# First phase: row sums of four tiles of 16 on TensorE, a third fold on GpSimd; TensorE's second-phase loop written out

### What is the reference?

```python
mean = x.mean(axis=(0, 2, 3)); var = x.var(axis=(0, 2, 3))
x_norm = (x - mean) * rsqrt(var + EPS) * bn_w + bn_b
# _zpool: max and mean over axis 1;  _gate: sigmoid of a 7x7 convolution of both (2 channels to 1)
o1 = gate over (C, W), pooled over H  * x_norm
o2 = gate over (H, C), pooled over W  * x_norm
o3 = gate over (H, W), pooled over C  * x_norm
out = x + gamma * (o1 + o2 + o3) / 3
```

### What does the change do?

In the first phase tiles 1, 5, 9 and 13 no longer go through GpSimd and VectorE for their row sums: TensorE transposes every eighth pixel of them and adds up (16 more turns for a tile), ScalarE copies the partial sums out, and four matmuls with a mask sum the eight slices of each row. Of the other 12 tiles all are folded twice, and every second one a third time. The mean of a channel comes from the column sums, which GpSimd adds over images. In the second phase the turns of `gate_h` are issued ahead of the waits for the stack, the sigmoids and the stack's copies stand in other steps, the last S convolution stands ahead of the pooling, and TensorE's loop over images is written out.

```diff
-    IDENTS = 10
+    IDENTS = 11
+    GROUP = (1, 5, 9, 13)
+    FOLDED = [k for k in range(TILES) if k not in GROUP]
+    GROUPED = UNITS // len(GROUP)
+    WIDE = TPX // P
+    SLICES = P // ROWS
+    MASK_AT = (TILES - 1) * ROWS
...
-    SPLIT_AT, SIGMOID, PICK_AT, STACK = after_turn(3), after_turn(4), after_turn(4), after_turn(6)
-    LEAVE_S, FIRST_S = after_turn(5), {t + 6 + part: part for t, part in TURN.items()}
+    SPLIT_AT, SIGMOID, PICK_AT = after_turn(3), after_turn(5), after_turn(4)
+    STACK, STACK_OLD, STACK_NEW = after_turn(6), after_turn(7), after_turn(8)
+    LEAVE_S, FIRST_S = after_turn(4), {t + (7 if part == LOW else 5): part for t, part in TURN.items()}
...
+        grouped = normed[:, 0, 1, :].rearrange("p (t c) -> p t c", c=C)
+        h_total = normed[:, 1, 1, TPX - C:TPX]
...
                     sp.wait_ge(max_step, halves_done)
-                    sp.wait_ge(fold_ready, halves_done)
+                    if k in GROUP:
+                        sp.wait_ge(w_grouped, halves_done)
+                    else:
+                        sp.wait_ge(fold_ready, halves_done)
                     sp.wait_ge(h_summed, halves_done)
...
+            def add_h(n):
+
+                pool.wait_ge(pools_out, n + 1)
+                pool.wait_ge(h_added, n + 1)
+                pool.tensor_tensor(h_total, h_total, pools[:, 0, :], ALU.add).then_inc(h_added, 1)
...
-                for k in range(TILES):
-                    b = k % 2
-                    if first and k == 3:
+                for i, k in enumerate(FOLDED):
+                    b = i % 2
+                    if first and i == 2:
+                        make_mask()
+                    if first and i == 3:
                         make_lines()
-                    if first and k == 4:
+                    if first and i == 4:
                         pickers()
+                    if not first and i == 2:
+                        add_h(n - 1)
                     pool.wait_ge(loaded[k], 16 * (n + 1))
-                    if not (first and k < 2):
-                        pool.wait_ge(fold_used, tile(n, k) - 1)
+                    if not (first and i < 2):
+                        pool.wait_ge(fold_used, folds(n, i) - 1)
                     px = image[:, k].rearrange("p f (r w) -> p f r w", w=W)
                     pool.tensor_tensor(folded[:, b], px[:, :, :, 0:W // 2], px[:, :, :, W // 2:W],
-                                       ALU.add).then_inc(fold_ready, 2)
-                    if quartered(k):
-                        pool.wait_ge(fold_ready, tile(n, k + 1) * 2)
-                        pool.tensor_tensor(folded2[:, b], folded[:, b, :, :, 0:W // 4],
-                                           folded[:, b, :, :, W // 4:W // 2], ALU.add).then_inc(fold2_ready, 1)
+                                       ALU.add).then_inc(fold_ready, 2 * HALVES if k - 1 in GROUP else HALVES)
+                    pool.wait_ge(fold_ready, tile(n, k + 1) * HALVES)
+                    pool.tensor_tensor(folded2[:, b], folded[:, b, :, :, 0:W // 4],
+                                       folded[:, b, :, :, W // 4:W // 2], ALU.add).then_inc(fold2_ready, 1)
+                    if third(i):
+                        pool.wait_ge(fold2_ready, folds(n, i + 1))
+                        pool.tensor_tensor(folded2[:, b, :, :, 0:W // 8], folded2[:, b, :, :, 0:W // 8],
+                                           folded2[:, b, :, :, W // 8:W // 4], ALU.add).then_inc(fold3_ready, 1)
 
             sweep1(0, True)
             with pool.Fori(1, N) as n:
                 sweep1(n)
+            add_h(N - 1)
...
-                        if not first and k == 0 and f == 0:
-                            act.wait_ge(totalled, n)
                         act.activation(square_junk, image[:, k, f, :], ACT.Square, bias=col(SHIFT, f),
                                        accum_out=squares[:, n, k, f:f + 1]).then_inc(squared, 1)
+                    if k in (GROUP[1] + 2, GROUP[3] + 2):
+                        half = int(k > GROUP[2])
+                        act.wait_ge(w_grouped, GROUPED * (n * len(GROUP) + 2 * half + 2))
+                        act.activation(grouped[:, 2 * half:2 * half + 2].rearrange("p t c -> p (t c)"),
+                                       turn_ps[:, half, :], ACT.Identity).then_inc(grouped_out, 1)
                 act.wait_ge(h_maxed, n + 1)
                 for f in range(HALVES):
                     last = act.activation(hmax[:, f], hmax_raw[:, f], ACT.Identity, scale=col(SIGN, f))
                 last.then_inc(pools_ready, 1)
-                act.wait_ge(fold_used, tile(n, TILES))
-                act.wait_ge(squared, tile(n, TILES) * HALVES)
-                for f in range(HALVES):
-                    last = act.activation(square_junk[:, f * H:(f + 1) * H], wsum[:, f, :], ACT.Identity,
-                                          accum_out=totals[:, n, f:f + 1])
-                last.then_inc(totalled, 1)
                 act.wait_ge(pools_turned, n + 1)
                 if not first:
                     act.wait_ge(pools_kept, 16 * n)
+                    act.wait_ge(h_added, n + 1)
...
+                    if goes(SIGMOID, s, fill, last):
+                        sigmoids(gate_image(j, SIGMOID[s]), SIGMOID[s], fill)
                     if goes(STACK, s, fill, last):
                         stack_first(gate_image(j, STACK[s]), STACK[s], fill or (first and STACK[s] == LOW))
                     if not fill:
                         scale(j, s // HALVES, s % HALVES, first, last)
                     if goes(TURNED, s, fill, last):
                         take_pools(gate_image(j, TURNED[s]), TURNED[s], fill)
-                    if goes(SIGMOID, s, fill, last):
-                        sigmoids(gate_image(j, SIGMOID[s]), SIGMOID[s], fill)
-                    if goes(STACK, s, fill, last):
-                        stack_rest(gate_image(j, STACK[s]), STACK[s])
+                    if goes(STACK_OLD, s, fill, last):
+                        stack_old(STACK_OLD[s])
+                    if goes(STACK_NEW, s, fill, last):
+                        stack_new(STACK_NEW[s], slice(2, PICKS))
...
-                        dve.wait_ge(totalled, n)
-                    if quartered(k):
-                        dve.wait_ge(fold2_ready, n * QUARTERED + quarters_before(k) + 1)
-                        sums = folded2[:, k % 2]
-                    else:
-                        dve.wait_ge(fold_ready, tile(n, k + 1) * 2)
-                        sums = folded[:, k % 2]
-                    dve.tensor_reduce(wsum[:, :, k * ROWS:(k + 1) * ROWS], sums, AX.X, ALU.add
-                                      ).then_inc(fold_used, 1)
+                    if k not in GROUP:
+                        i = FOLDED.index(k)
+                        if third(i):
+                            dve.wait_ge(fold3_ready, thirds(n, i) + 1)
+                        else:
+                            dve.wait_ge(fold2_ready, folds(n, i + 1))
+                        dve.tensor_reduce(wsum[:, :, k * ROWS:(k + 1) * ROWS],
+                                          folded2[:, i % 2, :, :, 0:W // 8 if third(i) else W // 4], AX.X, ALU.add
+                                          ).then_inc(fold_used, 1)
...
+                    if k in GROUP:
+                        group_w(n, k, first)
+                if first:
+                    pe.wait_ge(masked, 3)
+                for t, k in enumerate(GROUP):
+                    pe.wait_ge(grouped_out, 2 * n + t // 2 + 1)
+                    pe.matmul(csum_ps[:, C:2 * C], row_mask[:, MASK_AT - k * ROWS:MASK_AT - k * ROWS + P], grouped[:, t],
+                              start=t == 0, stop=False, skip_group_check=True)
                 pe.wait_ge(pools_ready, n + 1)
-                pe.wait_ge(fold_used, tile(n, TILES))
+                pe.wait_ge(fold_used, folds(n + 1, 0))
                 for f in range(HALVES):
-                    turn(csum_ps[:, f * P:(f + 1) * P], hmax[:, f])
+                    turn(csum_ps[:, f * P:(f + 1) * P], hmax[:, f], start=False)
                 for f in range(HALVES):
-                    last = turn(csum_ps[:, C + f * P:C + (f + 1) * P], wsum[:, f])
+                    last = turn(csum_ps[:, C + f * P:C + (f + 1) * P], wsum[:, f], start=False)
                 last.then_inc(pools_turned, 1)
+
+            def group_w(n, k, first=False):
+
+                t = GROUP.index(k)
+                if not first and t % 2 == 0:
+                    pe.wait_ge(grouped_out, 2 * (n - 1) + t // 2 + 1)
+                    pe.wait_ge(bands_ready, FLIPS)
+                for f in range(HALVES):
+                    at = t % 2 * C + f * P
+                    for w in range(WIDE):
+                        last = turn(turn_ps[:, t // 2, at:at + P], image[:, k, f, w::WIDE],
+                                    start=t % 2 == 0 and f == 0 and w == 0, stop=w == WIDE - 1)
+                last.then_inc(w_grouped, GROUPED)
 
...
```

(80 more changed lines are left out.)

### Where does the old version spend its time?

One profiled execution on the slowest core, in us unless ns is written; L12 is line 12 of the kernel. 1 busy time (PEld: TensorE's weight loads), 2 busy tenths in 40 slices (PEclk: granted clock), 3 DMA queues, 4 the chain that ended last, 5 costly groups with the idle time before them and its releaser, 6 DMA issues.

```text
span 2748.7 us, 55718 instructions
## 1 busy us (share of the span) xinstructions
PE 1909.1 (69%) x18900; PEld 1266.6 (46%) x18900; DVE 2614.1 (95%) x1887; ACT 2016.3 (73%) x2495; POOL 2186.1 (80%) x1207
## 2 busy tenths in 40 slices
PE   4665466456645777778777787777767777777774
PEld 4665466456645544434444444433434444444431
DVE  7999999999998999999999999999999999999997
ACT  5788778878877577777777777777777777777774
POOL 8999999999997576776767767677676776767767
PEclk8788778778876677766767667676776667766665
DMA  9999989989991089898988999898898998988985
GB/s 336 410 373 333 317 301 330 331 305 312 333 322 44 16 302 302 298 304 304 307 297 298 306 304 309 289 303 296 306 303 296 306 302 299 314 292 298 307 284 213
DMA packets 250052, 811.11 MB, mean 295 GB/s; under 512 B 47866, under 2 KB 53284, under 8 KB 249892
## 3 DMA queue, kind: packets, MB, share of 16 engines
q1 hardware_dynamic: 246488, 802.33, 84.4%
q10 hardware_dynamic: 3404, 6.30, 0.6%
HBM read 532.19 MB, written 276.34 MB: 294 GB/s over the span
## 4 chain that ended last, share of the span: by engine, by line
POOL 44%; issue 29%; DVE 13%; PE 9%; ACT 2%; POOLq 1%; DMA 1%; DVEq 0%; ACTq 0%; SPq 0%
POOL image L468 23%; POOL scaled L428 15%; DVE scaled L794 5%; PE conv_ps L899 4%; POOL cmax_b L432 3%; DVE cmax_b L777 3%; DVE wmax L767 2%; PE csum_ps L890 1%; DVE normed L712 1%; PE gates_ps L1007 1%; PE turn_ps L828 1%; DVE gates_ps L692 1%; POOL z_h L444 1%; PE csum_ps L828 1%; POOL gate_ws L459 1%
## 5 line engine op out<-in xcount | busy, mean ns | idle before, releaser
L468 POOL TENSOR_TENSOR image<-image,scaled 128x1024 f32<-128x1024 f32 x499 | 1177.4, 2362 | 453.4 <-DVE scaled L794 453.2
L613 ACT ACTIVATE scaled<-image,small 128x1024 f32<-128x1024 f32 x502 | 622.4, 1240 | 378.9 <-POOL image L468 378.6
L794 DVE TENSOR_TENSOR scaled<-gates_ps,scaled 128x1024 f32<-128x1024 f32 x502 | 603.3, 1202 | 76.6 <-PE gates_ps L828 36.9
L559 ACT ACTIVATE normed<-image,small 128x1024 f32<-128x1024 f32 x512 | 628.9, 1231 | 25.9 <-DVE cmax_b L777 15.3
L518 ACT ACTIVATE normed<-image,small 128x1024 f32<-128x1024 f32 x512 | 589.2, 1151 | 77.5 <-issue 16.6
L428 POOL TENSOR_TENSOR scaled<-image 128x1024 f32<-128x1024 f32 x256 | 604.2, 2371 | 8.1 <-DVE wmax L705 4.3
L692 DVE SCALAR_TENSOR_TENSOR gates_ps<-image,small,gates_ps 128x1024 f32<-128x1024 f32 x480 | 592.8, 1280 | 0.0
L777 DVE TRANSPOSE_TENSOR_REDUCE cmax_b<-normed 128x64 f32<-128x2048 f32 x256 | 588.8, 2300 | 0.0
L767 DVE TENSOR_REDUCE wmax<-normed 128x16 f32<-128x2048 f32 x256 | 580.1, 2266 | 5.4 <-ACT normed L559 5.3
L890 PE MATMUL csum_ps<-normed,mean_strip 128*32 128x128 f32 x8192 | 445.3, 353 | 125.4 <-ACT normed L559 100.7
L1007 PE MATMUL gates_ps<-pix,gw_stack 54*128 54x512 bf16 (+2 forms) x1024 | 429.4, 505 | 119.0 <-DVE scaled L794 91.5
(11 more groups left out here) (100 smaller groups left out, 1315.2 us busy)
## 6 DMA issues: line engine op xcount, KB each, us to landing
image<-in_x SPq DMA_DIRECT2D x256, 1024.0 KB, 7.5
out<-image SPq DMA_DIRECT2D x512, 512.0 KB, 4.2
image<-in_x SPq DMA_DIRECT2D x480, 512.0 KB, 5.0
kept_pools<-pools ACTq DMA_DIRECT2D x16, 384.0 KB, 2.3
pools<-kept_pools SPq DMA_DIRECT2D x16, 384.0 KB, 4.6
pix<-via_s SPq DMA_DIRECT2D x240, 12.0 KB
bands<-via_lines SPq DMA_DIRECT2D x1, 2688.0 KB, 12.8
via_s<-ws_parts SPq DMA_DIRECT2D x64, 24.0 KB, 4.0
```

The costliest lines, as they stand in the source:

```text
L468: pool.tensor_tensor(image[:, r, f, :], image[:, r, f, :], scaled_unit(s, last), ALU.add).then_inc(added, 1)
L559: act.activation(normed[:, k % 2, f, :], image[:, k, f, :], ACT.Identity, scale=col(A, f), bias=col(D, f)).then_inc(normed_ready, 1)
L613: act.activation(scaled_unit(s, last), image[:, r, f, :], ACT.Identity, scale=col(A3, f), bias=col(D3, f)).then_inc(scaled_ready, 1)
L794: dve.tensor_tensor(unit_px, gates_ps[:, f, :], unit_px, ALU.mult).then_inc(gated, 1)
```

### What were the times without the change?

| what | value |
|---|---|
| median of 3 runs | 2752.39 us (2747.55 to 3003.61) |
| profiled execution, its own time | 2750.43 us |
| its span | 2748.7 us |
| busy share of the span | VectorE 95%, GpSimd 80%, ScalarE 73%, TensorE 69% |
| VectorE busy from 170 to 880 us (first phase) | 690.8 us of 710 |
| GpSimd busy from 170 to 880 us | 692.1 us of 710 |
| VectorE busy from 1188 to 2600 us (second phase) | 1354.8 us of 1412 |
| moved by DMA | 811 MB, 410 GB/s at most in a slice |

### What was expected?

First phase bound by GpSimd and VectorE, both full, with GpSimd setting the pace after; second phase by VectorE, nearly always busy, only its waits removable. 2752 - 70 - 25 = 2657 us, range 2610 to 2705 us.

### Faster or slower?

Change in run time: -4.4%.

The changed kernel takes 2629.18 us, the median of four runs (2626.67 to 2630.57), against 2752.1 us: a ratio of 0.9558, 95% interval 0.9539 to 0.9576. The ratio leaves out one run of the kernel before, a slow one of 3003.61 us. The profiled execution took 2630.57 us, its span 2628.8 us.

A forecast was written before the change was run, and what follows sets the result against it.

The forecast's parts named there:

- The two terms of the sum: Savings subtracted from 2752 us: 70 us for the first phase, 25 us for the second.
- both full: First phase before the change: GpSimd's work 53.4 us and VectorE's 53.8 us, of 53.7 us for an image.
- The forecast's sum for VectorE before: First phase: VectorE's instructions for an image, given as 53.8 us, and two more reductions, with a little overlap.
- little: First phase: VectorE's instructions were said to overlap a little; no size was given.
- Its 47.5 us: First phase: VectorE's work for an image after the change, taken as 6.5 us less than before.
- a step failed: First phase: GpSimd, left with 48.9 us for an image, sets the pace; 4.8 us saved in each, 16 times, 77 us.
- The time before, 53.7 us: First phase: time of an image of 16 tiles, from 149 folded tiles in 500 us.
- forecast at 41 us: First phase: TensorE's work for an image, with 64 turns more (7.6 us) and a few matmuls, still below GpSimd's.
- The way to a slower kernel: First phase: every-eighth-element turns at 0.5 us make TensorE need 62 us an image, kernel near 2870 us; chance of slower 0.03.
- the forecast counted 25: Second phase: of VectorE's 36.9 us waiting for first spreads, 25 us go, as gate turns stand ahead of the stack waits.
- nothing: Second phase: no gain counted from VectorE's 31.0 us of waiting for ScalarE's scaled tiles.
- one step later: Second phase: how the forecast described the sigmoids' move; no gain was counted for the waits on ScalarE.

### Why the forecast of 2657 us held, and where its terms were off

The measured 2629 us lies in the forecast range of 2610 to 2705 us, and a gain of over 2% was forecast. The two terms of the sum were off in opposite directions: 70 us were forecast for the first phase and 25 for the second; 55 and 64 were measured in the trace. That the sum missed by only 28 us is in part luck: 15 us too much in one term made up for some of the 39 us too little in the other.

**Main cause.** The kernel got faster by two gains that add up. With the first phase's part of the change alone it took 2697.23 us (ratio 0.9811, 0.9795 to 0.9827), because GpSimd, which sets that phase's pace in the changed kernel, folds 12 tiles of an image in place of 16, and VectorE, before as full as GpSimd, was relieved with it. The part for the second phase gave the other 68 us. Nearly all of them are VectorE's waits there: its idle time fell from 83.7 to 22.5 us, by 61 us.

**First phase: who sets the pace.** The forecast said that GpSimd and VectorE were both full and that GpSimd would be the slower after the change, with 48.9 us for an image against 47.5. Measured were 49.0 and 47.0 us of busy time. With a third fold in all 12 tiles GpSimd had 4.0 us more and VectorE 1.9 us less to do for an image, the image took 4.5 us more, and the kernel 69 us more: GpSimd sets the pace. The forecast's sum for VectorE before, 32 x 1.279 + 12 x 0.680 + 4 x 1.211, is 53.9 us and not 53.8, and with the two further reductions 56.4. VectorE was busy for 52.6 us of an image, so its instructions overlap by 3.8 us, more than the "little" of the forecast. Its 47.5 us came from a difference, and so hardly suffered.

**First phase: the size.** Here a step failed. It took the sum of GpSimd's durations, 48.9 us, for the time of an image. The image takes 50.4 us: GpSimd stands still for 1.4 us, nearly all of it in gaps of about 0.08 us ahead of a second or third fold, which waits for the fold before it (in eight images 7.5 us over 96 second folds and 3.8 over 48 third ones). It had stood still for 1.2 us of an image before as well. The time before, 53.7 us, was counted from tiles in a window; from maximum to maximum it is 54.0 us. So 3.6 us were saved in an image and not 4.8, and 55 us in the phase (53.5 between the 16 maxima, 1.5 up to the first).

**First phase: TensorE.** It was forecast at 41 us for an image and was busy for 41. The way to a slower kernel, turns that read every eighth element at 0.5 us each, did not come: 512 of them took 62.3 us, 0.122 us each, and the turns of whole rows 0.120.

**Second phase: the first spreads.** Of 36.9 us of waiting the forecast counted 25, for the turns that now stand ahead of the waits. The wait went whole, and the turns were not its sole cause. With the old order of turns put back alone the kernel took 2628.70 us, no difference; with TensorE's loop put back alone 2635.85 us, 7 us more; with both 2648.19 us, 19 us more, and VectorE's wait for the first spread was back at 19.5 us. So the order of the turns is worth nothing beside the written-out loop and 12 us beside the loop, not 25. The runs fit one account: at an image's end TensorE has a reserve. The pause at the loop's end (about 2 us), the late turns and the rows of the S gate that come late from HBM draw on the same one, and only what exceeds it reaches VectorE. The forecast did not name the loop's pause, though the trace before shows it as 22.0 us of issue in 12 records.

**Second phase: the step that failed.** For VectorE's 31.0 us of waiting for ScalarE the forecast counted "nothing". It went to 6.1 us. ScalarE had stood for 71.3 us at the sigmoids, waiting for the S convolution, and the sigmoids stand in its program ahead of the scaling that VectorE needed. The forecast called the sigmoids "one step later"; in ScalarE's program they moved from the end of one step past a single normalisation (1.23 us), to ahead of the next step's scaling. TensorE's last S convolution moved ahead of the pooling and the spread of its step, and ScalarE's wait fell to 18.3 us. With the old steps put back alone the kernel took 2654.06 us (ratio 0.9653, 0.9637 to 0.9669), 25 us more, and the two waits stood at 26.5 and 75.6 us. The forecast looked up who VectorE waited for, and not what that engine was waiting for at the time.

**TensorE's clock is no rival in the second phase.** Its granted clock there was 0.69 before and 0.70 in the changed kernel. Two kernels with 0.69 each, the one with only the first phase's part and the one with loop and turns put back, took 1791.0 and 1746.1 us for that phase.

**What stays open.** With loop, turns and steps all old the second phase costs 68 us more, 19 of them for loop and turns and 25 for the steps alone. The 24 us left arise only when they meet. The S gate's rows fit: with all three old TensorE waits for them at the first spread 15 times, 17.5 us in all, with loop and turns alone old not once, and VectorE's wait for the first spread is 38.8 us against 19.5. But this delay was not put back by itself. Which of the moved steps (sigmoids, convolution, stack copies) freed ScalarE was not divided either.

### What carries over to other kernels?

When one engine feeds the bottleneck, follow the bottleneck's wait one engine back: a wait of the feeding engine for something else, placed in its program ahead of the work that is needed, can be removed by moving steps, here for 25 us. Delays that share a reserve do not add: put back one at a time they look free or nearly so (0 and 7 us), together they cost 19, so parts of a change are to be tried both singly and jointly. And a stage's time is the busy sum of its slowest engine plus that engine's small gaps (49.0 and 1.4 us here); the forecast of a saving should compare busy sum with busy sum, or period with period.

### What did the runs show of the hardware?

At the end of TensorE's loop over images the kernel before has a pause under "issue" in 12 records of up to 2.4 us, 22.0 us in all, and the changed kernel with the loop put back has 8 of up to 4.3 us; with the loop written out TensorE has no such record in the second phase. The Trainium skill, Advanced Engine Details and Errata, section Control Flow Timing, gives about 108 ns for a compare-and-branch, so the branch by itself is a small part of the pause. The Trainium skill, Runtime: NRT & Kernel Launch, section Instruction fetch mechanics, has it that a taken branch breaks the sequential prefetch: where its target lies outside the two pages that are held, the engine waits until the target's page is fetched by DMA. Pauses at the loop's end and none in straight code agree with that; the fetch itself no run here shows. Writing the loop out moved fewer bytes of instructions, not more: the page counts 1.98 MB on the instruction queue for the changed kernel and 2.44 MB with its loop put back.

GpSimd's third fold of 256 elements took 734 ns and its second of 512 took 1290, that is 2.17 ns for an element of each partition. The GPSIMD Engine Reference of the Trainium skill, section Performance versus the Vector engine, has about 2.6 cycles for an element of a two-input operation; at the 1.2 GHz that the Trainium skill, Advanced Engine Details and Errata, section Clock Domains, gives for GpSimd, that is 2.17 ns as well, an estimate from the pages' figures with which the trace agrees.

TensorE's weight loads of every eighth pixel are recorded with 192 ns against 148 for a whole row, and yet the turns follow each other at the same 0.12 us.
